# Four landing places for the down weights in place of two, and a later transpose of tile 1's h

**Profile.** How to read it: one execution, slowest core, us unless ns; L and a number is a source line. 1 busy time by engine, 2 the same in 40 slices (tenths; PEclk the granted TensorE clock), 3 DMA queues, 4 the chain that set the end, 5 groups by cost and what they waited for, 6 DMA issues and landing times.

```text
span 1674.0 us, 23463 instructions; the slowest of 8 cores (1664.6 to 1674.0 us)
## 1 busy us (share of the span) xinstructions
PE 1481.4 (88%) x7350; PEld 695.4 (42%) x7350; DVE 850.5 (51%) x1299; ACT 733.8 (44%) x854; POOL 162.0 (10%) x486
## 2 busy tenths in 40 slices
PE   2006677599999999999999999999999999999997
PEld 1003333244444444444444444444444444444443
DVE  4577767244444444444445554544555555555431
ACT  3567565233344344444444434444444444344421
POOL 0000111001001111111111110001111111100000
PEclk9999889699999999999999999999999999999999
DMA  9996867423333333433343333444444343334312
GB/s 301 308 307 184 266 191 220 138 56 81 84 85 86 87 87 88 88 83 74 76 91 77 78 82 84 95 96 97 98 96 84 78 88 80 86 76 90 83 44 51
DMA packets 294856, 190.09 MB, mean 114 GB/s; under 512 B 269264, under 2 KB 269264, under 8 KB 290128
## 3 DMA queue, kind: packets, MB, share of 16 engines
q1 hardware_dynamic: 294736, 188.60, 44.5%
HBM read 105.45 MB, written 17.30 MB: 73 GB/s over the span
## 4 chain that ended last, share of the span: by engine, by line
PE 82%; DMA 5%; DVE 4%; issue 3%; ACT 2%; SPq 2%; DVEq 1%; POOL 0%; ACTq 0%; POOLq 0%
PE pb L547 25%; PE pb L530 25%; PE pb L532 25%; PE pb L455 2%; DMA pt_p<-wg 2%; SPq L1119 2%; PE pb L500 2%; PE pb L482 2%; DMA sraw<-wu 2%; DMA kv<-wd 1%; PE pb L561 1%; DVE small L741 1%; DVE h_sb L715 1%; ACT wg8x L948 1%; ACT wd L948 1%
## 5 line engine op out<-in xcount | busy, mean ns | idle before, releaser
L530 PE MATMUL pb<-wg8x,xqT_sb 128*128 128x512 fp8e4 x2048 | 780.8, 381 | 14.9 <-DVE h_sb L715 7.5
L532 PE MATMUL pb<-wu,xqT_sb 128*128 128x512 fp8e4 x2048 | 780.4, 381 | 0.0
L547 PE MATMUL pb<-wd,hqT_a 128*128 128x512 fp8e4 x1920 | 433.2, 383 | 24.0 <-DVE wd L767 24.0
L715 DVE SCALAR_TENSOR_TENSOR h_sb<-pb,small,g_sb 128x512 f32<-128x512 f32 x256 | 192.1, 750 | 425.1 <-ACT g_sb L916 425.0
L916 ACT ACTIVATE g_sb<-pb,small 128x512 f32<-128x512 f32 x256 | 175.9, 687 | 470.5 <-PE pb L532 468.1
L530 PEld LDWEIGHTS pb<-wg8x,xqT_sb 128*128 128x128 bf16 x2048 | 201.3, 98 | 253.5 <-issue 23.2
L532 PEld LDWEIGHTS pb<-wu,xqT_sb 128*128 128x128 bf16 x2048 | 201.2, 98 | 234.6 <-issue 4.6
L547 PEld LDWEIGHTS pb<-wd,hqT_a 128*128 128x128 bf16 x1920 | 188.1, 99 | 248.9 <-issue 32.9
L718 DVE TENSOR_REDUCE small<-h_sb 128x1 f32<-128x512 f32 x256 | 175.6, 686 | 27.9 <-DVE h_sb L715 1.4
L925 ACT ACTIVATE hq<-h_sb,small 128x2048 int16<-128x2048 f32 x64 | 127.4, 1992 | 4.7 <-POOL small L1049 4.7
L736 DVE SCALAR_TENSOR_TENSOR x_sb<-pb,small,x_sb 128x1024 f32<-128x1024 f32 x30 | 38.5, 1284 | 147.0 <-PE pb L547 147.0
(11 more groups left out here) (125 smaller groups left out, 1038.4 us busy)
## 6 DMA issues: line engine op xcount, KB each, us to landing
x_sb<-x SPq DMA_DIRECT2D x64, 512.0 KB, 4.5
sraw<-wd SPq DMA_DIRECT2D x41, 512.0 KB, 6.8
sraw<-wu SPq DMA_DIRECT2D x15, 1024.0 KB, 10.4
y<-x_sb SPq DMA_DIRECT2D x30, 512.0 KB, 3.6
sraw<-wg SPq DMA_DIRECT2D x12, 1024.0 KB, 29.2
kv<-wd SPq DMA_DIRECT2D x23, 512.0 KB, 5.2
wg8x<-wg SPq DMA_DIRECT2D x3, 1024.0 KB, 31.0
pt_p<-wa SPq DMA_DIRECT2D x1, 1024.0 KB, 8.6
```

What stands on the lines that cost most here:

```text
L530: e.matmul(pb[n % 2][:, 0:512], xqT[t % 2][:, k * 128:(k + 1) * 128], wg8x[:, w0:w0 + 512], start=(k == 0), stop=(k == 7))
L532: inst = e.matmul(pb[n % 2][:, 512:1024], xqT[t % 2][:, k * 128:(k + 1) * 128], wu8[:, w0:w0 + 512], start=(k == 0), stop=(k == 7))
L547: inst = e.matmul(pb[2][:, half * 512:(half + 1) * 512], hqT(j)[:, k * 128:(k + 1) * 128], wd8[:, k * D + half * 512: k * D + (half + 1) * ...
L715: e.scalar_tensor_tensor(hc, pb[n % 2][:, 512:1024], c1u[t % 2], g_s[n % 2], ALU.mult, ALU.mult).then_inc(sem["st"], 1)
```

**Starting point.**

| what | value |
|---|---|
| time, median of 3 | 1676.17 us (1675.28 to 1727.09) |
| the profiled execution: time, span of the slowest core | 1675.52 us, 1674.0 us |
| spans of the 8 cores | 1664.6 to 1674.0 us |
| TensorE matmul (PE) busy | 1481.4 us, 88% |
| VectorE (DVE) busy | 850.5 us, 51% |
| ScalarE (ACT) busy | 733.8 us, 44% |
| PE in the chain that ended last | 82% |
| DMA, mean | 114 GB/s |

**Task.**

```python
def _weight_quant(w):
    scale = 1.0 / jnp.clip(jnp.mean(jnp.abs(w)), 1e-05)
    return jnp.clip(jnp.round(w * scale), -1.0, 1.0) / scale
def _act_quant(x):
    scale = 127.0 / jnp.clip(jnp.max(jnp.abs(x), axis=-1, keepdims=True), 1e-05)
    return jnp.clip(jnp.round(x * scale), -128.0, 127.0) / scale
def _bitlinear(x, w):
    return jnp.einsum('bsi,oi->bso', _act_quant(x), _weight_quant(w))
def ffn(x):
    return _bitlinear(silu(_bitlinear(x, w_gate)) * _bitlinear(x, w_up), w_down)
x = x + attention(_layernorm(x)) @ Wo
x = x + ffn(_layernorm(x))
```

**Patch.** Three things, all in the first iterations. (1) `T1`, the memory of `pt_p`, is used as two half places `T1a` and `T1b` for the down weights, for the sums and for the rounding, so that there are 12 half places for the sums in place of 10, and four in place of two that any late piece may use. (2) Since tile 1's transposed h goes into that memory, its four transposes move from the gate and up slots of iteration 2 to the slots d2 and d3 (quarters 0 and 1, behind the first down product's third and fourth quarter) and to behind d3 (quarter 2, then two quarters of the second down product, quarter 3, then the other two). (3) The sums of the down weights are dealt to later slots, all before d0 of iteration 1, and more of the rounding is dealt to earlier ones: by c7 of iteration 2, 28 pieces are behind, where it was 21. Which piece of the up weights lies in which place, and which of four pieces DVE scales, follows from this. `x_to_bf16` and `x_round` of slot c7 stand at another point of their slot.

```diff
-UP_ORDER = [3, 11, 14, 2, 6, 10, 15, 5, 7, 12, 13, 4, 8, 9, 0, 1]
+UP_ORDER = [4, 10, 14, 3, 7, 11, 15, 2, 6, 12, 13, 5, 9, 8, 0, 1]
...
-DOWN_SUM_AT = [("S4a", "S4b", "S5a", "S5b", "T2a", "T2b", "S6a", "S6b", "S7a", "S7b")[q % 10] for q in range(32)]
+HALVES = ("S4a", "S4b", "S5a", "S5b", "T1a", "T1b", "T2a", "T2b", "S6a", "S6b", "S7a", "S7b")
+DOWN_SUM_AT = [HALVES[q % 12] for q in range(32)]
...
-        cand = [s for s in ("T2a", "T2b", "S7b", "S7a", "S6b", "S6a", "S5b", "S5a")
-                if s not in regions or (q < 4 * regions[s] and q % 4 != 3)]
+        cand = [s for s in ("T1a", "T1b", "T2a", "T2b", "S7b", "S7a", "S6b", "S6a", "S5b", "S5a")
+                if s not in regions or (q < 4 * regions[s] and q % 4 != 1)]
...
-    for it, n in ((0, (0, 0, 0, 0, 1, 2, 2, 2, 1, 1, 1, 1)), (1, (2, 2, 3, 2, 2, 3, 2, 2, 3))):
+    for it, n in ((0, (0, 0, 0, 0, 0, 1, 1, 2, 1, 2, 2, 1)), (1, (2, 2, 3, 3, 3, 3, 3, 3))):
...
-    for it, n in ((1, (0, 0, 0, 0, 0, 0, 0, 0, 0, 1, 1, 1)), (2, (2, 2, 2, 3, 2, 2, 2, 3, 3, 4, 4))):
+    for it, n in ((1, (0, 0, 0, 0, 0, 0, 0, 0, 0, 2, 2, 2)), (2, (2, 2, 3, 3, 3, 3, 3, 3, 2, 2))):
...
-H_BEHIND = {(1, "o"): (0,), (1, "qk"): (1, 2), (1, "x"): (3,), (2, "l"): (0, 1), (2, "qk"): (2, 3)}
+H_BEHIND = {(1, "o"): (0,), (1, "qk"): (1, 2), (1, "x"): (3,), (2, "x"): (0, 1, 2, 3)}
...
-           2: (("c2", "c3"), ("c3", "c4"), ("c6", "c7"), ("c7", "c7"))}
+           2: (("d2", "d2"), ("d3", "d3"))}
...
         def h_transpose(t, b):
             tr_begin(("h%d" % b, t))
             e.wait_ge(sem["hb"], 2 * t + b // 2 + 1)
+            if t == 1:
+                e.wait_ge(sem["exp"], CB[5])
...
+                    if it == 2 and c >= 2:
+                        h_transpose(1, c - 2)
...
-            for j in down_of(it)[1:]:
-                for q in range(4):
-                    down(j, q)
+            if it == 2:
+                h_transpose(1, 2)
+                down(1, 0)
+                down(1, 1)
+                h_transpose(1, 3)
+                down(1, 2)
+                down(1, 3)
                 downs += 1
...
             if it == 2:
                 output(0)
+                for b in (2, 3):
+                    evacuate(("h%d" % b, 1), [(hqT(1)[:, 1024 * b:1024 * (b + 1)], trb)])
```

More of the change, by code:

```diff
@@ L28 @@
 SLOTS = ("c0", "c1", "c2", "c3", "c4", "c5", "c6", "c7", "d0", "d1", "d2", "d3")
-UP_ORDER = [3, 11, 14, 2, 6, 10, 15, 5, 7, 12, 13, 4, 8, 9, 0, 1]
+UP_ORDER = [4, 10, 14, 3, 7, 11, 15, 2, 6, 12, 13, 5, 9, 8, 0, 1]
 GATE_AT = ["S0", "S1", "S2", "S3", "G1", "S4", "S5", "S6", "G2", "S7", "S8", "S9", "G3", "S10", "S11", "T1"]
-UP_AT = {3: "T0", 11: "T2", 14: "S0", 2: "S1", 6: "S2", 10: "S3", 15: "S0", 5: "S4", 7: "S5", 12: "S6", 13: "S7",
-         4: "S8", 8: "S9", 9: "T1", 0: "S10", 1: "S11"}
+UP_AT = {4: "T0", 10: "T2", 14: "S0", 3: "S1", 7: "S2", 11: "S3", 15: "S0", 2: "S4", 6: "S5", 12: "S6", 13: "S7",
+         5: "S8", 9: "S9", 8: "T1", 0: "S10", 1: "S11"}
 UP_AGAIN = {14: "S10", 15: "S11"}
@@ L83, in _plan @@
     put(-1, "w", ("ut", 0), ("uq", 0), ("uq", 1))
-    for p, k in zip(range(2, 16), (0, 0, 0, 0, 1, 1, 2, 2, 3, 3, 4, 4, 5, 5)):
+    for p, k in zip(range(2, 16), (0, 0, 0, 0, 1, 1, 2, 2, 3, 3, 4, 4, 5, 6)):
         put(0, "c%d" % k, ("uq", p))
     q = 0
-    for it, n in ((0, (0, 0, 0, 0, 1, 2, 2, 2, 1, 1, 1, 1)), (1, (2, 2, 3, 2, 2, 3, 2, 2, 3))):
+    for it, n in ((0, (0, 0, 0, 0, 0, 1, 1, 2, 1, 2, 2, 1)), (1, (2, 2, 3, 3, 3, 3, 3, 3))):
         for sl, k in zip(SLOTS, n):
@@ L109, in on_act @@
 def on_act(kind, i):
-    return i % 2 == 0 if kind[1] == "a" else i % 4 != 3
+    return i % 2 == 0 if kind[1] == "a" else i % 4 != 1
 SUM_COUNT = {}
@@ L186 @@
             + ["w" + s for s in ["G0", "G1", "G2", "G3"] + ["S%d" % i for i in range(12)] + ["T0", "T1", "T2"]]
-            + ["w" + s for s in ["T2a", "T2b"] + ["S%d%s" % (i, h) for i in (4, 5, 6, 7) for h in "ab"]])
+            + ["w" + s for s in ["T1a", "T1b", "T2a", "T2b"] + ["S%d%s" % (i, h) for i in (4, 5, 6, 7) for h in "ab"]])
 ENG_SEMS = ["wacast", "ones", "bn", "rs", "ln1", "qkv", "qev", "s", "mx", "exp", "negm", "wx", "av", "oc", "wo", "x1add",
@@ L313, in place @@
             return kv[:, 2048:6144].bitcast(F32)
+        if s in ("T1a", "T1b"):
+            o = 0 if s == "T1a" else 2048
+            return pt_p[:, o:o + 2048].bitcast(F32)
         if s in ("T2a", "T2b"):
@@ L469, in scores @@
                     e.wait_ge(sem["exp"], CB[t])
-                if t == 4:
-                    e.wait_ge(sem["ptev"], len(TR))
             elif b == 3:
@@ L595, in tensor_prog @@
                 if s[0] == "c" and it in H_SLOTS:
-                    for b in range(4):
+                    for b in range(len(H_SLOTS[it])):
                         if H_SLOTS[it][b][0] == s:
@@ L788, in vector_prog @@
                 if s == "c7" and it in H_SLOTS:
-                    for b in range(4):
+                    for b in range(len(H_SLOTS[it])):
                         if H_SLOTS[it][b][1] == s:
                             evacuate(("h%d" % b, it - 1), [(hqT(it - 1)[:, 1024 * b:1024 * (b + 1)], trb)])
+                if at_slot("xb", it, s) and s == "c7" and has_a:
+                    x_to_bf16(at)
                 if s[0] == "c" and c >= 1 and has_f:
@@ L821, in vector_prog @@
                     block_max(qt, c)
-                if at_slot("xb", it, s) and has_a:
+                if at_slot("xb", it, s) and s[0] == "d" and has_a:
                     x_to_bf16(at)
@@ L944, in weight_scaled @@
             if kind == "uq" and i >= 4:
-                e.wait_ge(sem["scaled"], scaled_count[("uq", i // 4 * 4 - 2)])
+                e.wait_ge(sem["scaled"], scaled_count[("uq", i // 4 * 4 - 1)])
             if kind == "dq" and i >= 8 and i % 4 == 0:
@@ L964, in scalar_prog @@
                 c = int(s[1])
+                if at_slot("xq", it, s) and s == "c7" and has_a:
+                    x_round(at)
                 if s[0] == "c" and c >= 1 and has_f:
@@ L976, in scalar_prog @@
                     exp_block(qt, 0)
-                if at_slot("xq", it, s) and has_a:
+                if at_slot("xq", it, s) and s[0] == "d" and has_a:
                     x_round(at)
@@ L1095, in load_pred @@
                 return UP_AGAIN_PRED[i]
-            if kind == "da" and i < 10:
-                return ("uq", {"S4": 5, "S5": 7, "T2": 11, "S6": 12, "S7": 13}[DOWN_SUM_AT[i][:2]])
+            if kind == "da" and i < 12:
+                return ("uq", {"S4": 2, "S5": 6, "T1": 8, "T2": 10, "S6": 12, "S7": 13}[DOWN_SUM_AT[i][:2]])
             return before[(kind, i)]
@@ L1127, in x_reload @@
             if t in (1, 2):
-                e.wait_ge(sem["wq"], 16 + 4)
+                e.wait_ge(sem["wq"], 16 + 5)
             elif t == 3:
```

**Forecast.** The prediction took the rounding of the down weights to hold the kernel around the change. It summed -21 + 4.3 us, with another 3 us from moved transposes, to about -20 us: 1656 us, range 1646 to 1668.

**Effect.** New time over old: 0.9867, so faster.

The changed kernel takes 0.9867 of the time of the kernel before, 95% interval 0.9839 to 0.9896: 22.3 us of 1676 (17 to 27 us). Its undisturbed runs took 1653.0 and 1653.56 us; the others of its four runs, up to 1707.73 us, had the cores of one die on a lower clock and are left out of the ratio. The forecast was 1656 us.

The account below looks back on a forecast made before the run.

Parts of the forecast that it names:

- 21 us off the wait: First down product, iteration 2: of TensorE's 24.0 us wait for clipped pieces, 21 us would go.
- four landing places in place of two: Late rounding pieces: reload, scale and clip take about 7 us, so 3.5 us a piece with two places, 1.8 with four.
- the 28 pieces ahead of the product: Rounding in slots up to c7 of iteration 2: 28 of 32 pieces, not 21; counted within the 21 us.
- 8 x 0.23 = 1.8 us: TensorE price of each of the four transposes of tile 1's h, 7.4 us in all.
- +4.3 us behind the first product: Cost of a transpose, its copy and delayed output, 2.5 us, plus the fourth transpose inside the second product, 1.8 us.
- -3 us in the gate and up slots: Gain from transposes leaving a stretch where TensorE was nearly full, another 3 us.
- already called even: Gate and up stretch: TensorE gains 7.4 us from departing transposes, but more DVE clips then hold it; net put at even.
- Forecast 3 us: First down product: some 3 us of TensorE's 24 us wait were expected to stay.
- its strongest counter-argument: Seven more pieces on DVE and ACT stretch gate and up slots by the saved wait; bare transposes add 4 us: 1680 us.

Follow-up runs that it names:

- a shorter row of last pieces: Tested in reverse: changed kernel with two places, old deal, and pieces 23, 26, 27 kept out of S7b, so seven pieces share two places; 0.9954 of the kernel before.

**Why the prediction was right.**

The forecast was 1656 us and -20 us; measured are 0.9867 and -22.3 us. The main cause is the one it named: before, TensorE waited 24.0 us in the first down product for rounded pieces of the down weights; after, it waits 5.7 us, and the first product, from first to last matmul, shrinks from 42.3 to 23.1 us in the mean of the cores, 19.2 of the 21.6 us by which the next iteration's down product comes earlier. The forecast had less well how the rest is made up, and there its nearness is partly luck: it took 21 us off the wait, where 18.4 went (means of the cores: 24.0 to 5.5 us), and what it had too high behind the first product, and left out ahead of the small product that gives the scale of the down weights, made up for it.

- **The two more places.** The forecast gave 21 us to four landing places in place of two, with the 28 pieces ahead of the product as part of the same term. With the two places taken back alone, 7.7 us of the gain are lost: the kernel ran at 0.9913 of before. They are the largest single part, about 8 us, and how they work is as forecast: with them ACT waits 6.5 us for loads of the down weights, without them 19.0 us. With three places the ratio was 0.9891.
- **The deal.** With four places and the old deal, 21 pieces ahead of the first product and not 28, TensorE waited 12.9 us although the loads were nearly in time (6.4 us of waits of ACT). The new deal is a gain of its own, about 4 to 5 us by ratios whose intervals overlap, 3.4 to 6.8 us by the time from the scale to the end of the first product. It adds to that of the places: with both taken back 9.9 us stayed, where adding up the parts gives 10.9 us.
- **The transposes.** This is the step that was mis-sized. The forecast priced a quarter of h, eight transposes, at 8 x 0.23 = 1.8 us, from the mean length of one record, and summed the move to +4.3 us behind the first product and -3 us in the gate and up slots, which it had already called even. Records of successive matmuls overlap: in the chain of waits eight transposes take 0.45 us, in the kernel before already. So from the last matmul of the first product to the next iteration's down product it became 0.3 us longer (47.3 to 47.6 us, means of the cores) and not 4.3 us. The move alone, in the kernel before, made it 4.2 us faster (0.9975, 1.8 to 6.4 us). The Trainium skill, in "TensorE: Matmul & The Clock Gate", section "Back-to-back issue gap", gives columns / 2.4 + 2.5 ns at the full clock, 56 ns for 128 columns, as the gap of an isolated matmul, and about 81 ns for a stream of weight loads and matmuls in a real kernel. The trace agrees with the first, with 0.45 us / 8 = 56 ns, though each transpose here has a weight load of its own.
- **The clock.** The forecast said nothing of it. In the kernel before, the second down product began at the lower of TensorE's two levels on five of the eight cores, and took 15.66 us for 64 matmuls there; on the other three it began at the full clock and took 13.97 us. With the change it begins at the full clock on all eight, and takes 7.07 + 6.91 = 13.98 us on the slowest core. That came with the late transposes and not with the shorter wait: with the late transposes alone TensorE still waited 24.6 us for clips, and the second product began at the full clock on all eight cores. In the mean of the cores it is worth 0.6 us of that product, which the copies and transposes put there take back.
- **What stays of the wait.** Forecast 3 us, measured 5.7 us. It is not the loads: with half of each load left out 5.2 us of wait stayed. In the program the attention of tile 4 stands ahead of the last pieces, on ACT and DVE, and during the last 5.35 us of the wait DVE is busy for 5.13 us; no run moved that work.
- **The gate and up slots.** The forecast called them even, and its strongest counter-argument was that DVE and ACT would stretch them by what the product no longer waits for. From the scale to the first down product it was 41.9 us before and 41.2 us after, in the mean of the cores. That is a balance: moving the transposes out alone gave 39.0 us, and with four places the new deal took 41.2 us where the old one took 38.9 us. With two places the new deal took 44.5 us. So the counter-argument's stretching is there, 2.3 us with four places, but small.

Summed by the runs: places about 8 us, deal about 4, late transposes about 4, a shorter row of last pieces that have only the two places 2 to 3, and some 3 us whose part in the change these runs do not separate. To these may belong what lies ahead of the scale: the small product that gives it starts 2.1 us earlier than before (230.9 and 233.0 us, means of the cores), with the sums in twelve places and later slots, which the forecast put at nothing.

**What to carry to other kernels.**

When a product waits for pieces that are loaded, rounded and counted, look at two things apart from each other: how soon a place can be filled again (here the idle time of the scaling engine for loads, 19.0 against 6.5 us), and how many pieces the program puts ahead of the product (here 12.9 us of wait with the loads nearly all in time). Each had its own share, and undoing one alone left most of the gain. Price a row of matmuls by the time between their starts, as the chain of waits has it (0.45 us for eight), and not by the mean length of a record (8 x 0.23 us). And look at a clock effect on all cores before counting it: on the slowest core it was 1.7 us, in the mean 0.6 us.

**What the runs showed of the hardware.**

TensorE's clock after a wait was the surprise. The stretch from the first down product to the next gate and up product, on the slowest core, before and then after the change. Columns: start and end, length, busy us of TensorE's matmuls, its weight loads, VectorE, ScalarE and GpSimd with their instructions, the granted clock of TensorE, busy share of the DMA engines, GB/s.

```profile
321.40:339.20 17.80, 15.71 (x66) 6.79 (x66) 1.51 (x17) 0.00 (x0) 0.00 (x0) 0.90 0.17 59
```

```profile
296.60:314.10 17.50, 15.50 (x89) 7.57 (x87) 3.40 (x20) 2.00 (x1) 0.00 (x0) 1.00 0.19 61
```

The changed kernel does 23 more matrix instructions in its 17.50 us than the other in its 17.80 us, the 24 transposes of three quarters among them, at a granted clock of 1.00 against 0.90. In both kernels the quarter of the first product right behind the wait is slow, 6.58 us before and 6.24 us after for 16 matmuls, at a granted clock of 0.54 and 0.57; at full clock 64 take 13.81 us, so at 2.4 GHz 16 would take 3.45 us, and at 1.2 GHz twice that. So a wait of 5.7 us cost nearly as much behind it as one of 17.3 us. The second product is another matter: before, TensorE stood idle for 2.1 us more between the two, and on five of the eight cores the clock was low again (0.60 in the first 4 us on the slowest, 1.00 on the other three); in the changed kernel, and in the one with the late transposes alone, it was 1.00 on all eight. The kernels that stay at 1.00 are those with transposes in this gap; why they do is not shown, since no run put them there without the rest of the move.

The second was that DMA engines at 0.93 of their time, 285 GB/s, were not what held the changed kernel: with half of the down weights' bytes left out the wait of TensorE went from 5.5 to 5.3 us only, in the mean of the cores, and the time from the scale to the end of the first product from 64.3 to 62.3 us.
